# Two bias vectors: from adds on VectorE and GpSimd to one bf16 matmul per pair of tiles

### What is the reference?

```python
def _forward(x, ...):                      # DEPTH = 4 layers, EMB 256, FF 1024
    for i in range(DEPTH):
        h = _layernorm(x, ln1_g[i], ln1_b[i])
        x = x + _linear_attn(h, Wq[i], Wk[i], Wv[i], Wo[i], bo[i])
        h = _layernorm(x, ln2_g[i], ln2_b[i])
        x = x + (gelu(h @ W1[i] + b1[i]) @ W2[i] + b2[i])
    return x
...
xn = _layernorm(x)
x = x + gnn(xn, edges, ...) + _forward(xn[None], ...)[0]
...
    out_x = out_x.transpose(0, 2, 1, 3).reshape(B, N, INNER)
    return out_x @ W_out + b_out           # slice attention of layernorm(x), added to x
```

### What does the change do?

The biases `b2` and `b_out` are split into three bf16 parts like the others and placed in `bias3`. Each bank of two tiles in "down" and "output" is opened by one matmul of ones (3 x 125) with the three parts, spread twice over the bank (3 x 512), and the matmuls behind it add to it. The adds on VectorE and GpSimd, their semaphores and the loads of `b2_rows` go. The estimated time of "down" in the list is 1.75 instead of 1.65, the edges are placed after 1.55 instead of 1.57 per column, and the first join 1 earlier. Group 1 of the last residual is loaded into its usual buffer, one stage later than before.

```diff
--- before.py
+++ after.py
@@ -71,8 +71,6 @@
         for f in range(FB):
             if f in (1, 2) and s >= 1 and l < LAST:
                 put(0.0, ("h1_scale", "h1_apply")[f - 1], l, s - 1)
-            if f == 4:
-                put(0.0, "add_b2", l, s)
             if f == FB - 1 and s >= 1 and l < LAST:
                 put(1.05 * tiles(s - 1) / GT, "h1_t", l + 1, s - 1)
             put(1.7 * tiles(s) / GT, "up", l, s, f)
@@ -80,7 +78,7 @@
     def feed_forward_down(l, s, i, norm_beside=False):
 
         for h in range(2):
-            put(1.65, "down", l, s, i, h)
+            put(1.75, "down", l, s, i, h)
             if norm_beside:
                 put(0.0, ("ln2_scale", "ln2_apply")[h], l, s + 1)
 
@@ -226,7 +224,7 @@
         at += 8.0 if k < COUNT_STEP else 4.5 if k < first_part else 7.0
         if k == first_part:
             sorted_part = at
-    edges_at = sorted_part + 1.57 * EC
+    edges_at = sorted_part + 1.55 * EC
     beside.append((edges_at, ("edges",)))
     beside.append((edges_at + 18.0, ("records",)))
     beside.append((edges_at + 30.0, ("rows",)))
@@ -244,7 +242,7 @@
         blocks.append((k * apart, ("edge", k)))
         if k <= NB + 2:
             blocks.append(((k + 0.5) * apart, ("edge_half", k)))
-    beside.append((added - 13.0, ("join", 0)))
+    beside.append((added - 14.0, ("join", 0)))
     beside.append((added - 3.5, ("join", 1)))
     order, at = [], 0.0
     for (item, us), free in zip(stages, spare):
@@ -302,7 +300,7 @@
     x_d = [dram(f"residual{i}", (N, D)) for i in range(2)]
     q_d = dram("queries", (NGR, P, KC * GT * R))
     sw_d = dram("slice_weights", (NGR, P, PAIRS * GT * R))
-    bias_d = dram("bias_parts", (3, DEPTH * D), BF16)
+    bias_d = dram("bias_parts", (3, 2 * DEPTH * D + D), BF16)
     wls_d = dram("slice_logit_weights", (P, KC * SL))
 
     ctx = ExitStack()
@@ -319,9 +317,10 @@
         eighth3 = sb("eighth3", [3, P], BF16)
         part_mask = sb("part_mask", [3, 3])
         BFEAT, BSL, BO = 0, WF, WF + SL
-        NBIAS = BO + DEPTH * D
+        B2 = BO + DEPTH * D
+        BOUT = B2 + DEPTH * D
+        NBIAS = BOUT + D
         bias3 = sb("bias3", [3, NBIAS], BF16)
-        b2_rows = sb("b2_rows", [R, D])
         cols = sb("cols", [P, P])
         NLN = DEPTH * KC
         NCOL = 4 * NLN + DEPTH * FB + PAIRS
@@ -383,9 +382,9 @@
         awv = awb.rearrange("p (h k) -> p h k", h=HG)
         braw = acc[0:3, 0:BO]
         KB = DEPTH * D // P
-        NFLAT = KB
+        NFLAT = 2 * KB + KC
         bflat = acc[:, 12000:12000 + NFLAT]
-        in_flat = ((bo, 0, KB),)
+        in_flat = ((bo, 0, KB), (b2, KB, KB), (b_out, 2 * KB, KC))
         bparts = [acc[:, 12032 + 32 * i:12032 + 32 * i + NFLAT // 2].bitcast(BF16) for i in range(3)]
         bhi = acc[0:3, 7168:7168 + BO // 2].bitcast(BF16)
         bres = acc[0:3, 8960:8960 + BO]
@@ -501,7 +500,7 @@
         d_rows, d_rowsin = sem("d_rows"), [sem(f"d_rowsin{i}") for i in range(NR)]
         d_tid, d_tidload = sem("d_tid"), sem("d_tidload")
         d_wqkv = [sem("d_wqkv0"), sem("d_wqkv1")]
-        d_wo, d_w1, d_w2, d_b2 = sem("d_wo"), sem("d_w1"), sem("d_w2"), sem("d_b2")
+        d_wo, d_w1, d_w2 = sem("d_wo"), sem("d_w1"), sem("d_w2")
         d_x = [sem(f"d_x{i}") for i in range(3)]
         d_xst = [sem(f"d_xst{i}") for i in range(3)]
         d_table, d_q, d_qin = [sem("d_table0"), sem("d_table1")], sem("d_q"), [sem(f"d_qin{i}") for i in range(3)]
@@ -523,7 +522,7 @@
         cnt_set, tid_set, pos_set = sem("cnt_set"), sem("tid_set"), sem("pos_set")
         oh_set, ohT_set, sc_set, p_set = sem("oh_set"), sem("ohT_set"), sem("sc_set"), sem("p_set")
         as_set, rec_set, ew_set, tot_set, join_set, sw_set, wbd_zero = sem("as_set"), sem("rec_set"), sem("ew_set"), sem("tot_set"), sem("join_set"), sem("sw_set"), sem("wbd_zero")
-        lg_set, pbd_set, x1_set = sem("lg_set"), sem("pbd_set"), sem("x1_set")
+        lg_set, pbd_set = sem("lg_set"), sem("pbd_set")
 
         q_exp, k_alpha, w_relu, w_exp, sw_exp, lg_exp = (sem("q_exp"), sem("k_alpha"), sem("w_relu"), sem("w_exp"),
                                                          sem("sw_exp"), sem("lg_exp"))
@@ -533,8 +532,7 @@
         use = lambda p, s: NGR * p + s
         x_loaded = lambda p, s: (d_x[use(p, s) % 3], 16 * (use(p, s) // 3 + 1))
         x_stored = lambda p, s: (d_xst[use(p, s) % 3], 16 * (use(p, s) // 3 + 1))
-
-        x_of = lambda p, s: ek[0:R, :] if (p, s) == (DEPTH + 1, 1) else xs[use(p, s) % 3][:, :]
+        x_of = lambda p, s: xs[use(p, s) % 3]
         h1_of = lambda p, s: h1b[use(p, s) % 2]
         a_end = lambda *item: a_at[item] + A_FILLS[item[0]](*item[1:])
         v_end = lambda *item: v_at[item] + V_FILLS[item[0]](*item[1:])
@@ -566,15 +564,10 @@
                 slot, _ = x_loaded(p, s)
                 if use(p, s) >= 3:
                     before = divmod(use(p, s) - 3, NGR)
-                    if (p, s) == (DEPTH + 1, 1):
-
-                        e.wait_ge(v_done, attend_end(LAST, PRE))
-                    elif before[0] <= DEPTH:
+                    if before[0] <= DEPTH:
                         e.wait_ge(*x_stored(*before))
                     else:
                         e.wait_ge(join_set, before[1] + 1)
-                        if before[1] == 1:
-                            e.wait_ge(*x_stored(DEPTH, PRE))
                     if before[0] < DEPTH:
                         e.wait_ge(h1_set, nth(*before))
                 e.dma_start(tiles_of(x_of(p, s), s), node_rows(source, s)).then_inc(slot, 16)
@@ -595,10 +588,6 @@
             def fetch_x(l, s):
                 e.wait_ge(*x_stored(l, s))
                 load_x(l + 1, s, x_d[l % 2])
-
-            def load_b2(l):
-                of = b2[l] if l < DEPTH else b_out
-                e.dma_start(b2_rows[:, :], of.partition_broadcast(R)).then_inc(d_b2, 16)
 
             def load_xo(s):
                 e.dma_start(tiles_of(xo, s), node_rows(x, s)).then_inc(d_xo, 16)
@@ -649,7 +638,7 @@
                         for _, at, k in in_flat:
                             e.dma_start(bias_d[i, at * P:(at + k) * P].rearrange("(p k) -> p k", p=P),
                                         bparts[i][:, at:at + k]).then_inc(d_flatout, 16)
-                    e.wait_ge(d_flatout, 16 * 3)
+                    e.wait_ge(d_flatout, 16 * 9)
                     e.dma_start(bias3[:, BO:NBIAS], bias_d).then_inc(d_flatin, 16)
                 elif stage == "x_t":
                     s, = at
@@ -658,7 +647,6 @@
                     if s == 4:
                         load_rows(d_wo, Wo_sb[:, :], Wo[0], KC)
                         load_rows(d_w1, W1_sb[:, :], W1[0], KC)
-                        load_b2(0)
                     if s == 6:
                         load_qkv(1)
                 elif stage == "feats":
@@ -731,17 +719,13 @@
                     store_x(l + 1, s, x_d[(l + 1) % 2])
                     if s == NGR - 1:
                         load_rows(d_w2, W2_sb[:, :], W2[l + 1], FB)
-                        load_b2(l + 1)
                 elif stage == "total":
                     s, = at
                     e.wait_ge(tot_set, s + 1)
                     store_x(DEPTH, s, x_d[DEPTH % 2])
-                    if s == END:
-                        load_b2(DEPTH)
                     if s + 1 < NGR:
                         load_xo(s + 1)
-                    if s == PRE - 1:
-                        e.wait_ge(*x_stored(DEPTH, 1))
+                    if s == PRE:
                         load_x(DEPTH + 1, 1, x_d[DEPTH % 2])
                     if s == END:
                         e.wait_ge(a_done, a_end("up", LAST, END, FB - 1))
@@ -831,15 +815,6 @@
                     for f in range((h - 1) * PART, min(EC, h * PART)):
                         e.indirect_dma_start(rec_d, bass.IndirectOffsetOnAxis(ap=pos_i[:, f:f + 1], axis=0),
                                              r3[:, f, :], None).then_inc(d_rec, 16)
-                elif stage == "join":
-
-                    s, = at
-                    t0, nt = groups[s]
-                    x1 = accv[:, t0 * ROW:(t0 + nt) * ROW].rearrange("p (t n) -> p t n", n=ROW)[:, :, 0:D]
-                    if s == 0:
-                        e.wait_ge(d_b2, 16 * (DEPTH + 1))
-                    e.wait_ge(h1_set, nth(DEPTH, s))
-                    e.tensor_tensor(x1, x1, bc(b2_rows[:, :].unsqueeze(1), [R, nt, D]), ALU.add).then_inc(x1_set, 1)
                 elif stage == "records":
                     e.wait_ge(rec_set, 1)
                     for i in range(2):
@@ -1287,7 +1262,7 @@
                 elif stage == "slice_bias":
                     e.wait_ge(v_done, v_end("slice_setup", PAIRS - 1))
                     bias_in_parts(BSL, SL).then_inc(slice_bias_set, 1)
-                    e.wait_ge(d_flat, 16)
+                    e.wait_ge(d_flat, 48)
                     for i in range(3):
                         e.tensor_copy(bparts[i], bflat).then_inc(flat_set, 1)
```

(20 more changed lines are left out.)

### What does the profiler show before the change?

The page is one execution under the profiler, slowest core; times in us unless marked ns, Lnnn a source line. Parts: engine busy times, 40 slices in busy tenths (PEclk is TensorE's granted clock), DMA queues, the critical chain, the costliest instruction groups (busy, mean ns, idle before and its releaser), DMA issues.

```text
span 3401.0 us, 43859 instructions
## 1 busy us (share of the span) xinstructions
PE 3181.4 (94%) x13823; PEld 2295.3 (67%) x13823; DVE 2365.6 (70%) x6176; ACT 1186.3 (35%) x2126; POOL 2033.3 (60%) x1759
## 2 busy tenths in 40 slices
PE   6888899999999999989999999998999999999989
PEld 4566666677767777766767776676767676765568
DVE  7998888855445554453588887777767676769951
ACT  3443233333333333333343343333443434322220
POOL 3210277777777777777547777774777777701100
PEclk9999999999999999999999999999999999999989
DMA  3422122222322222232245554455555555422225
GB/s 120 129 85 89 43 39 51 46 51 42 87 41 51 51 48 43 42 95 38 73 128 154 151 142 142 136 146 153 152 155 156 157 156 158 136 70 86 75 92 178
DMA packets 225934, 339.13 MB, mean 100 GB/s; under 512 B 51375, under 2 KB 179507, under 8 KB 225454
## 3 DMA queue, kind: packets, MB, share of 16 engines
q0 software_dynamic: 67840, 119.33, 16.5%
q1 hardware_dynamic: 119950, 162.55, 14.6%
q10 hardware_dynamic: 37920, 54.45, 4.9%
HBM read 248.03 MB, written 87.29 MB: 99 GB/s over the span
## 4 chain that ended last, share of the span: by engine, by line
PE 53%; POOL 22%; DVE 13%; issue 8%; DMA 2%; ACT 2%; DVEq 0%; ACTq 0%; SPq 0%
POOL arena L798 22%; PE bank_a L1760 13%; PE bank_v L1773 13%; PE bank_a L1677 3%; PE bank_v L1705 3%; PE bank_v L1665 3%; PE bank_v L1834 3%; PE bank_v L1748 3%; PE bank_v L1921 3%; PE bank_a L1606 2%; PE bank_v L1846 2%; PE bank_e L1815 2%; DVE acc L1135 1%; DMA arena<-gather_table,arena 1%; ACT arena L867 1%
## 5 line engine op out<-in xcount | busy, mean ns | idle before, releaser
L832 POOL DMA_INDIRECT edge_records<-acc x800 | 969.7, 1212 | 419.0 <-issue 419.0
L798 POOL DMA_INDIRECT arena<-gather_table,arena x880 | 959.6, 1090 | 350.5 <-issue 263.2
L1773 PE MATMUL bank_v<-W_sb,gT 128*125 128x256 f32 x3200 | 732.9, 381 | 5.9 <-ACT gT L867 3.6
L1760 PE MATMUL bank_a<-hT,W_sb 128*128 128x500 f32 (+1 forms) x1664 | 709.8, 575 | 7.8 <-issue 4.3
L1773 PEld LDWEIGHTS bank_v<-W_sb,gT 128*125 128x125 f32 x3200 | 597.0, 189 | 99.5 <-ACT gT L867 6.9
L1760 PEld LDWEIGHTS bank_a<-hT,W_sb 128*128 128x128 f32 x1664 | 317.5, 193 | 315.1 <-issue 295.0
L1815 PE MATMUL bank_e<-arena 128*125 128x260 f32 x1760 | 453.8, 402 | 0.0
L867 ACT ACTIVATE gT<-bank_a,cols 128x500 f32<-128x500 f32 (+1 forms) x416 | 272.6, 661 | 380.8 <-PE bank_a L1760 379.8
L1815 PEld LDWEIGHTS bank_e<-arena 128*125 128x125 f32 x1760 | 321.3, 192 | 46.5 <-issue 1.4
L867 ACT ACTIVATE hT<-bank_a,cols 128x500 f32<-128x500 f32 (+1 forms) x208 | 144.8, 746 | 475.1 <-PE bank_a L1606 447.0
L1209 DVE TENSOR_TENSOR arena<-arena 128x1024 f32<-128x1024 f32 x220 | 268.1, 1219 | 0.0
(11 more groups left out here) (282 smaller groups left out, 4428.7 us busy)
## 6 DMA issues: line engine op xcount, KB each, us to landing
residual<-xs SPq DMA_DIRECT2D x60, 500.0 KB
xs<-residual SPq DMA_DIRECT2D x59, 500.0 KB
arena<-edge_rows ACTq DMA_DIRECT2D x220, 125.0 KB
queries<-qT_out SPq DMA_DIRECT2D x48, 500.0 KB, 3.3
qT_in<-queries ACTq DMA_DIRECT2D x39, 500.0 KB
arena<-gather_table,arena POOLq DMA_INDIRECT x880
edge_records<-acc POOLq DMA_INDIRECT x800
slice_weights<-arena SPq DMA_DIRECT2D x12, 1000.0 KB, 5.0
```

What stands on the lines that cost most here:

```text
L798: e.indirect_dma_start(g_of(j)[:, i, :], None, table_d, bass.IndirectOffsetOnAxis(ap=node[:, TE * j + i:TE * j + i + 1].bitcast(I32), axis ...
L832: e.indirect_dma_start(rec_d, bass.IndirectOffsetOnAxis(ap=pos_i[:, f:f + 1], axis=0), r3[:, f, :], None).then_inc(d_rec, 16)
L1760: o = e.matmul(b[:, 0:n], W[:, k, f * P:(f + 1) * P], hv[:, k, 0:n], start=k == 0, stop=k == KC - 1)
L1773: o = e.matmul(b[0:R, i % 2 * D:(i % 2 + 1) * D], gv[:, f, i * R:(i + 1) * R], W2_sb[:, f * D:(f + 1) * D], start=f == 0, stop=f == FB - 1)
```

### How fast was the old version?

| | |
|---|---|
| median of three runs | 3402.8 us (3402.77 to 3408.45) |
| profiled execution, its own time | 3402.8 us |
| its span in the profile | 3401.0 us |
| PE (TensorE matmul) busy | 3181.4 us, 94% |
| DVE (VectorE) busy | 2365.6 us, 70% |
| POOL (GpSimd) busy | 2033.3 us, 60% |
| ACT (ScalarE) busy | 1186.3 us, 35% |
| granted TensorE clock, mean | 0.982 of full |

### What was predicted before the run?

The prediction took TensorE as the bound in every down and output group, with GpSimd's gather chain beside it from about 1750 to 2980 us. Its sum was 67 - 35 = +32 us, giving 3435 us, range 3408 to 3460 us.

### Faster or slower?

Change in run time: +0.73%.

The changed kernel takes 3423.7 us (median, 3419.25 to 3435.97) against 3402.8 us; the ratio is 1.0073 (95% interval 1.0055 to 1.0089): slower by 0.7%. The ratio is not the quotient of these two medians: it is taken over all executions of both kernels, and the fourteen of the changed kernel have a median of 3428.0 us.

What follows compares the result with a forecast made beforehand.

Steps and rivals of the forecast that it cites:

- direction: Whole kernel: predicted slower, chance 0.85, against 0.08 for faster and 0.07 for within 0.2%.
- 67 us for 125 matmuls: TensorE, down stages (100) and output (25): 125 added bias matmuls at 0.54 us each cost 67 us.
- The price of a bias matmul: Read in the slice logits: each bias matmul costs TensorE about 0.54 us, its change of weights included.
- Nothing in the output stage to hide it: Output stage: TensorE has no gap, so 13.5 us of added matmuls are paid with nothing to offset them.
- A lighter VectorE gives part of the edge waits back: Edge blocks: removing 61.2 us of VectorE adds returns at most part of their 53.9 us of waits for VectorE.
- 35 idle us of TensorE filled: Beside GpSimd's gathers, about 1750 to 2980 us: earlier edge work lets 35 of TensorE's 78 idle us be filled.

### Why was the prediction right in direction and near in size?

**The outcome in one sum.** The changed kernel took 0.7% more (ratio 1.0073, 1.0055 to 1.0089), 24.4 us between the profiled spans: +14.1 us in the output stage for 25 bias matmuls, +17.5 us in the slice stages for a residual group that is now loaded too late for its join (the add of the residual to the sums of the edges), and -7.1 us for all that lies ahead, where 100 more matmuls were made up for by an earlier placement of the edge blocks. The forecast was +32 us, 3435 us: 67 us for 125 matmuls, less 35 us of TensorE's idle time filled.

**The price of a bias matmul: right.** It was read from the slice logits of the kernel before as 0.54 us, change of weights included, although its record is 0.425 us long and its stream 0.2165 us. The output stage went from 93.0 to 107.1 us, 0.56 us each, and the stretch of the second layer with 25 of them from 576.7 to 589.5 us, 0.51 us each. The same stretch one layer earlier grew by 13.6 us, but 4 us of that came with the new placement (600.9 instead of 596.9 us in the kernel before with nothing else changed), so that 0.38 us each are left there. The weight load of the bias starts together with its own matmul, and that of the next float32 matmul only behind it. By the Trainium skill, page "TensorE: Matmul & The Clock Gate", section "Architectural detail: the array is 16× 32×32, not 1× 128×128", TensorE can pull weight loads ahead of matmuls in flight. The trace agrees between float32 matmuls, where 16 follow each other at 0.2165 us with loads of 0.19 us hidden; at the bias matmul the rows show no such overlap, and there the measurement decides.

**Nothing in the output stage to hide it: right.** 13.5 us were forecast, 14.1 us measured.

**A lighter VectorE gives part of the edge waits back: wrong.** With the 52 adds left out and nothing in their place the kernel took 3404.1 us (ratio 1.0002, 0.9989 to 1.0014), and the edge blocks waited 57.1 us for VectorE instead of 53.9 us. VectorE was the engine named in the wait, but its adds did not set the pace. In the changed kernel this wait did fall, to 21.2 us; the new placement alone, with the adds still there, had brought it to 36.4 us. The 13 adds of GpSimd were not left out alone; the stretch in which they lay, from the first slice logits to the output stage, was 280.4 us with them and 282.1 us without them, in the changed kernel with the early load put back.

**35 idle us of TensorE filled: mechanism right, size wrong.** The price of 125 matmuls, 68 us, less what was measured, leaves 65 us absorbed. TensorE's idle time from the first edge matmul to the last went from 78 to 36 us, and with the granted clock there at 0.99 instead of 0.98 the edge matmuls were busy for 442.0 instead of 453.8 us, 394 instead of 402 ns each. The cause is the placement: with only the three placement numbers changed, the kernel before took 3387.8 us (ratio 0.9957, 0.9940 to 0.9974), and with the old ones the changed kernel took 3461.4 us (ratio 1.0173, 1.0150 to 1.0196). The stretch from the first to the last edge matmul was 1233 to 1243 us in all eight kernels measured, the two and six variants of them, beside gathers of GpSimd that for most of it waited for nothing but their own issue. With the new placement it was 1236.1 us without any bias matmul and 1234.1 us with 39 of them in it, 21 us at 0.54 us each: that part was nearly free. The part ahead of it is paid for. 58 of the bias matmuls stand there (58 x 0.54 = 31 us); the placement moved 33 us of other TensorE work from ahead of the first edge matmul to beside the gathers, and it came at 1747.95 instead of 1748.2 us. Without the bias matmuls the new placement could not bring in all of that: TensorE came to the edge records before GpSimd had scattered them and stood 14.87 us for them, so that the start came only 10.9 us earlier. The changed kernel has no such stop; the bias matmuls stand in its place. One pair of runs adds little to this: 50 bias matmuls issued a second time in the first two layers gave a ratio of 1.0092 (1.0074 to 1.0109), in the last two 1.0065 (1.0050 to 1.0080), against 1.0073 (1.0055 to 1.0089) with none doubled. The order agrees, but the intervals overlap.

**The late load: not foreseen.** The prediction named the adds and small loads that went, not that the last residual's group 1 lost its own buffer. Its load now waits for the store of a group that had just been finished (issued at 3014.03, load at 3022.05 us, add at 3028.99 us). VectorE waits for it in the middle of its order, and TensorE stands 11.05 us for a bank that VectorE empties behind that add. With the early load put back the ratio fell from 1.0073 to 1.0026, and the stretch from the first slice logits to the output stage from 297.9 to 282.1 us. The late load does this only together with the new placement: the changed kernel with the old placement had it too, but its stop was 3.47 us long and the stretch 285.6 us, and the kernel before with the new placement, whose load is early, had 280.5 us. The stop costs more than its own length: for the 25 us behind it TensorE was granted 0.57 of its clock, near the 1.2 GHz level, and four matmuls took 3.77 instead of 1.98 us. By the Trainium skill, page "TensorE: Matmul & The Clock Gate", section "Part 1: The HAM clock gate (the "warmup" mystery)", the clock is halved after idleness and given back by activity; the order of this trace's windows agrees: 0.57 behind the stop, then 1.00.

**Misses that partly cancelled.** 30 us more were absorbed than the 35 forecast, and 17.5 us of stop were not in the sum; 4 us more ahead of the first bias matmul were not either. That point came at 335.2 instead of 331.3 us, and it goes with the change: 335.0 to 338.0 us in the five kernels that have the bias matmuls, 331.2 to 332.6 us in the three that have not; which part of the change does it was not isolated. 68 - 65 + 17.5 + 3.9 = 24.4 us. The 65 us are what this sum needs, not a reading of their own. The total was near for this reason too, by luck, not only because the price was right.

**What stays open.** Whether GpSimd's issue of the gathers or the transfers behind it sets the 1233 to 1243 us was not separated. Nor was the share of the 65 us that idle time and clock each gave back: the readings above, 42 us less idle time and 12 us shorter edge matmuls, come to 54 us. And that work beside the gathers is nearly free was seen up to the 39 bias matmuls of this change; 39 more of 0.22 us went with a stretch 4.0 us longer.

### What carries over to other kernels?

Price an added matmul by the repeat time of the same sequence elsewhere in the trace, not by its stream or its record. Then ask on which side of a fixed chain of another engine it falls: here work beside the gathers was nearly free and work ahead of them was not, so the numbers that place the stages were worth more (by the ratios 15 us in the kernel before and 34 us in the changed one) than the 52 VectorE adds that the change removed (no change of time, ratio 1.0002). When a diff frees a buffer or an early load in passing, follow that buffer's next load to the wait that it ends.

### What did the runs show of the hardware that was not expected?

A wait of 13.57 us for one load turned into 17.5 us of the stretch behind it. 11.1 us of it are the stop; behind it the same work, from the third tile's logits to the first slice sums, took 27.6 instead of 19.3 us, 8.3 us more at the lower clock; some 2 us of it came back later. And a second bf16 bias matmul behind the first, with the same weights, costs little: the pair's record is 0.64 us long where the single one has 0.42 us, so it adds 0.22 us, against 0.54 us for the first. The rest of that price, about 0.32 us, belongs to the passage from float32 matmuls to the bias matmul and back; whether the type of the weights or their 3 rows make it was not separated.
